# Own-key products of two batches on both row halves, ranks in another bank, a new order of the main loop, and contiguous final sums

### Which function is being tuned?

```python
h = tok_ref(x, mask, rel_dist, ...)            # embeddings, masked neighbour sums, w1, layernorm, silu, w2
h = h + attn_ref(layernorm(h), ...)            # allowed = (j < i) & (j % 2 == 1) | (i == j)
h = h + ffn_ref(layernorm(h), ...)             # top 2 of 16 experts, silu(x w1) * (x w2), then w3
```

### What does the change do?

The own-key operands of two batches now lie on partitions 0 to 63 and 64 to 127, and `own_key` multiplies them one behind the other, each on its half of the rows, after both batches of a pair have been attended; before, each batch's own product came right behind its `attend` and lay on partitions 0 to 63. The rank is written to `ps_g0` instead of `ps_g1`. The lists of TensorE, ScalarE, VectorE and (by one step) GpSimd are put in a new order. At the end the sums are formed in the contiguous `picked_out[0]` from a contiguous copy of the residual, in six chunks instead of five, and some `keep_streaming` matmuls are added around the expert stage's start. On VectorE `gate_first` and `slots` are each split, their first instruction becoming a step of its own (`gate_logits`, `slot_base`).

```diff
-        v_even = sb("v_even", [HALF, GB, H, DH + 1])
+        v_even = sb("v_even", [P, NP, H, DH + 1])
...
-        p_diag = sb("p_diag", [HALF, NP, 2 * H])
+        p_diag = sb("p_diag", [P, NP, H])
...
-        pv_even = sb("pv_even", [HALF, NP, 2 * H, DH + 1])
+        pv_even = sb("pv_even", [P, NP, H, DH + 1])
...
-        CUTS = [0, 20, 38, 52, 60, NB]
+        CUTS = [0, 8, 22, 38, 52, 60, NB]
...
+        base_rows = resid[:, 0:NB // 2, :, :].rearrange("p b i f -> p (b i) f")
...
-                sp.dma_start(tokens[:, at, :], resid[:, at, 0, :]).then_inc(resid_moved, 16)
+                sp.dma_start(tokens[:, at, :], picked_out[0][:, at, :]).then_inc(resid_moved, 16)
...
                 wait(pe, v_ready[3], g)
-                wait(pe, slot_ready, g - 1)
+                wait(pe, pick_step, 12 * (g - 2) + 1)
...
                 if i == 0:
                     wait(pe, gz_ready, g + 1)
+                    wait(pe, slot_ready, g - 1)
...
-                wait(pe, pv_ready[b // 2], g + 1)
                 for j in range(4):
-                    mm(ps_z[:, par, j * w:(j + 1) * w], probs_t[:, par, j, :], v_odd[:, b, j, :, :], start=(j == 0))
-                mm(ps_z[0:HALF, par, 0:4 * w], ident[0:HALF, 0:HALF],
-                   pv_even[:, b // 2, par * H:(par + 1) * H, :].rearrange("p h d -> p (h d)"),
-                   start=False).then_inc(z_done[b], 1)
+                    last = mm(ps_z[:, par, j * w:(j + 1) * w], probs_t[:, par, j, :], v_odd[:, b, j, :, :],
+                              start=(j == 0), stop=False)
+                last.then_inc(z_done[b], 1)
+
+            def own_key(g, p):
+
+                wait(pe, pv_ready[p], g + 1)
+                passed_by(pe)
+                for par in range(2):
+                    at = slice(par * HALF, (par + 1) * HALF)
+                    last = mm(ps_z[0:HALF, par, 0:H * (DH + 1)], ident[at, at],
+                              pv_even[at, p, :, :].rearrange("p h d -> p (h d)"), start=False)
+                last.then_inc(own_done, 1)
...
                 wait(pe, before_ready, g)
-                at = ps_g1[:, 384:384 + GB * NE]
+                if there(g, 2):
+                    wait(pe, gz_ready, g + 3)
+                    wait(pe, exp_ready, 3 * (g + 2) + 1)
+                else:
+                    wait(pe, v_ready[2], NG)
+                at = ps_g0[:, 384:384 + GB * NE]
...
+            values(0, 0)
             pe.wait_ge(dve_const, WO_AT)
 
             def body(g):
 
                 scores(g, 0)
                 diagonal(g)
-                values(g, 0)
+                values(g, 2)
                 values(g, 1)
                 if there(g, -1):
                     project_out(g - 1, 1)
-                values(g, 2)
+                if there(g, 1):
+                    tok_weighted(g + 1)
                 values(g, 3)
                 if there(g, 1):
-                    tok_weighted(g + 1)
+                    tok_neighbors(g + 1)
                 scores(g, 1)
-                turn_probs(g, 0)
-                if there(g, 1):
-                    tok_neighbors(g + 1)
-                attend(g, 0)
                 if there(g, -1):
                     gate_y(g - 1)
-                turn_probs(g, 1)
+                if there(g, 1):
+                    tok_z(g + 1)
+                turn_probs(g, 0)
                 if there(g, -1):
                     gate(g - 1)
                 if there(g, 1):
-                    tok_z(g + 1)
+                    h_bias(g + 1)
+                turn_probs(g, 1)
+                attend(g, 0)
                 attend(g, 1)
+                if there(g, 1):
+                    tok_w2(g + 1)
+                own_key(g, 0)
                 turn_probs(g, 2)
-                if there(g, 1):
-                    h_bias(g + 1)
+                if there(g, 2):
+                    tok_embed(g + 2)
                 turn_z(g, 0)
                 if there(g, 1):
-                    tok_w2(g + 1)
+                    turn_y(g + 1)
                 project_out(g, 0)
                 if there(g, -1):
                     rank(g - 1)
                 turn_probs(g, 3)
-                if there(g, 2):
-                    tok_embed(g + 2)
                 attend(g, 2)
-                if there(g, 1):
-                    turn_y(g + 1)
                 attend(g, 3)
                 if there(g, 1):
                     keys(g + 1, 0)
+                own_key(g, 1)
+                if there(g, 1):
                     keys(g + 1, 1)
+                    even_qk(g + 1, 0)
                 turn_z(g, 1)
                 if there(g, 1):
-                    even_qk(g + 1, 0)
                     even_qk(g + 1, 1)
+                    values(g + 1, 0)
...
-            keep_streaming(ps_g0[:], 58)
+            keep_streaming(ps_scores[:, 0, :], 67)
...
+                if isinstance(i, int) and i == 0 and q:
+                    keep_streaming(ps_g0[:], 2)
...
+                if isinstance(i, int) and i == 0:
+                    keep_streaming(ps_g1[:], 3 if q == 0 else 2)
...
             def body(g):
 
                 softmax(g, 0)
                 if there(g, -1):
-                    gate_squares(g - 1)
-                if there(g, 1):
-                    tok_wt(g + 1)
+                    gate_y(g - 1)
+                if there(g, 1):
+                    tok_exp(g + 1)
                 turn_probs(g, 0)
-                if there(g, -1):
-                    rstd(g - 1, ss_c, rs_c, c_stats, c_rstd, y2_ready)
-                if there(g, 1):
-                    tok_squares(g + 1)
-                values(g, 3)
-                if there(g, 1):
-                    rstd(g + 1, ss_a, rs_a, a_stats, a_rstd, z_ready)
-                if there(g, -1):
-                    gate_y(g - 1)
+                if there(g, 1):
+                    tok_sigmoid(g + 1)
                 turn_probs(g, 1)
+                own_softmax(g, 0)
                 softmax(g, 1)
                 if there(g, 1):
-                    tok_exp(g + 1)
-                    tok_sigmoid(g + 1)
-                turn_probs(g, 2)
-                turn_z(g, 0)
-                if there(g, 1):
                     h_squares(g + 1)
-                own_softmax(g, 1)
-                if there(g, 1):
                     set_resid(g + 1)
                     rstd(g + 1, ss_b, rs_b, b_stats, b_rstd, y_ready)
+                turn_probs(g, 2)
+                own_softmax(g, 1)
+                turn_z(g, 0)
                 if there(g, 2):
                     tok_nbr(g + 2)
                 if there(g, -1):
+                    high_weights(g - 1)
+                if there(g, 1):
+                    high_parts(g + 1)
+                    whole_y(g + 1)
+                if there(g, -1):
                     gap(g - 1)
                 turn_probs(g, 3)
-                if there(g, -1):
-                    high_weights(g - 1)
-                if there(g, 1):
-                    whole_y(g + 1)
-                    high_parts(g + 1)
+                if there(g, 1):
                     keys(g + 1, 0)
                     keys(g + 1, 1)
                     even_k(g + 1, 0)
+                turn_z(g, 1)
+                if there(g, 1):
                     even_k(g + 1, 1)
-                turn_z(g, 1)
-                if there(g, 1):
                     values(g + 1, 0)
+                    values(g + 1, 2)
                     values(g + 1, 1)
-                    values(g + 1, 2)
-                    own_softmax(g + 1, 0)
+                if there(g, 2):
+                    tok_wt(g + 2)
+                gate_squares(g)
+                if there(g, 1):
+                    values(g + 1, 3)
+                if there(g, 2):
+                    tok_squares(g + 2)
+                rstd(g, ss_c, rs_c, c_stats, c_rstd, y2_ready)
+                if there(g, 2):
+                    rstd(g + 2, ss_a, rs_a, a_stats, a_rstd, z_ready)
 
...
-                dve.tensor_tensor(p_diag[:, p, :].rearrange("p (b c r) -> p c b r", b=2, c=2), d,
-                                  by_bank(row_max[0:HALF, p, :]), ALU.subtract).then_inc(dsub_ready[p], 1)
+                for par in range(2):
+                    ins = dve.tensor_tensor(
+                        p_diag[par * HALF:(par + 1) * HALF, p, :].rearrange("p (c r) -> p c r", c=2),
+                        d[:, :, par, :], by_bank(row_max[0:HALF, p, :])[:, :, par, :], ALU.subtract)
+                ins.then_inc(dsub_ready[p], 1)
...
-                wait(dve, z_done[2 * p + 1], g)
-                dve.tensor_tensor(pv_even[:, p, :, :], v_even[:, 2 * p:2 * p + 2, :, :].rearrange("p b h d -> p (b h) d"),
-                                  bc(p_diag[:, p, :], DH + 1), ALU.mult).then_inc(pv_ready[p], 1)
+                wait(dve, own_done, 2 * g + p - 1)
+                dve.tensor_tensor(pv_even[:, p, :, :], v_even[:, p, :, :], bc(p_diag[:, p, :], DH + 1), ALU.mult).then_inc(pv_ready[p], 1)
 
             def denominators(g, p):
 
```

(140 more changed lines are left out.)

### What did one profiled run look like?

How to read it: one execution, slowest core, us unless ns; L and a number is a source line. 1 busy time by engine, 2 the same in 40 slices (tenths; PEclk the granted TensorE clock), 3 DMA queues, 4 the chain that set the end, 5 groups by cost and what they waited for, 6 DMA issues and landing times.

```text
span 709.7 us, 15544 instructions
## 1 busy us (share of the span) xinstructions
PE 584.8 (82%) x3930; PEld 449.2 (63%) x3931; DVE 409.0 (58%) x1099; ACT 355.1 (50%) x850; POOL 378.6 (53%) x485
## 2 busy tenths in 40 slices
PE   3698999999999999999999999788888878888700
PEld 2367777777767767767767767544776756667500
DVE  4745877866866866866866876541334333343305
ACT  1355675675675675675675676312333333333300
POOL 6521365465465456456456334261477777777750
PEclk9979999999999999999999999998689899798955
DMA  3920110110110110110110000012264222220029
GB/s 81 181 63 1 31 50 18 40 50 15 41 51 14 40 52 14 40 52 14 39 53 21 11 22 17 10 47 45 49 141 95 58 59 58 51 55 28 27 76 299
DMA packets 82259, 37.43 MB, mean 53 GB/s; under 512 B 62198, under 2 KB 74742, under 8 KB 82230
## 3 DMA queue, kind: packets, MB, share of 16 engines
q1 hardware_dynamic: 70502, 25.44, 16.0%
q0 software_dynamic: 8704, 9.06, 4.0%
q10 hardware_dynamic: 3024, 2.58, 1.6%
HBM read 22.73 MB, written 14.32 MB: 52 GB/s over the span
## 4 chain that ended last, share of the span: by engine, by line
PE 55%; DVE 15%; issue 12%; ACT 8%; POOL 5%; DMA 3%; DVEq 1%; SPq 0%; POOLq 0%; ACTq 0%
PE bank L621 18%; PE ps_scores L621 12%; PE ps_z L621 11%; PE bank L1002 3%; PE bank L797 3%; ACT v_odd L1165 3%; PE bank L979 2%; ACT v_even L1167 2%; POOL expert_out L611 2%; PE bank L819 2%; DVE parts_t L1503 2%; PE bank L719 1%; PE bank L669 1%; ACT parts_t L1139 1%; DMA ew_high<-expert_out 1%
## 5 line engine op out<-in xcount | busy, mean ns | idle before, releaser
L611 POOL DMA_INDIRECT expert_out<-y_rows,ends x144 | 139.4, 968 | 64.7 <-issue 40.4
L566 POOL DMA_INDIRECT sorted_rows<-rows,slot_u x128 | 131.0, 1023 | 51.4 <-issue 41.5
L453 POOL TENSOR_SCALAR one_hot<-ids_sb,atom_no 100x512 bf16<-100x512 int32 x16 | 25.8, 1612 | 113.7 <-PE bank L621 102.7
L621 PE MATMUL ps_z<-v_odd,probs_t 128*128 128x66 f32 x512 | 67.5, 275 | 1.2 <-ACT probs_t L1182 0.7
L621 PEld LDWEIGHTS ps_z<-v_odd,probs_t 128*128 128x128 f32 x512 | 62.1, 191 | 2.5 <-issue 1.3
L1165 ACT ACTIVATE v_odd<-bank 64x128 f32<-64x128 f32 x128 | 35.2, 275 | 38.0 <-PE bank L621 36.1
L1314 ACT ACTIVATE x_t<-bank 128x512 fp32r<-128x512 f32 x36 | 21.5, 598 | 56.8 <-PE bank L979 56.8
L621 PE MATMUL bank<-ew_sb,probs 128*128 x288 | 46.2, 313 | 1.2 <-ACT probs L1320 0.9
L1182 ACT ACTIVATE probs_t<-bank 128x512 f32<-128x512 f32 x64 | 38.1, 595 | 16.5 <-PE bank L797 14.8
L621 PEld LDWEIGHTS bank<-ew_sb,probs 128*128 128x128 f32 x288 | 42.3, 225 | 5.3 <-issue 2.8
L1780 DVE TENSOR_TENSOR g_sb<-probs_t,ps_scores 128x512 f32<-128x512 f32 x18 | 12.4, 687 | 52.5 <-ACT probs_t L1327 52.5
(11 more groups left out here) (256 smaller groups left out, 1468.7 us busy)
## 6 DMA issues: line engine op xcount, KB each, us to landing
pads<-sorted_rows SPq DMA_DIRECT2D x142, 33.0 KB, 1.8
rel_sb<-_fside_BSS_rel_dist_dram SPq DMA_DIRECT2D x32, 128.0 KB, 2.7
ids_sb<-in_x_dram SPq DMA_DIRECT2D x16, 200.0 KB
expert_out<-y_rows,ends POOLq DMA_INDIRECT x144, 2.2
ew<-in_L_ffn_w_dram SPq DMA_DIRECT2D x4, 512.0 KB, 10.4
sorted_rows<-rows,slot_u POOLq DMA_INDIRECT x128
out_dram<-resid SPq DMA_DIRECT2D x32, 64.0 KB, 2.2
resid<-out_dram ACTq DMA_DIRECT2D x1, 2048.0 KB, 14.1
```

What stands on the lines that cost most here:

```text
L453: pool.tensor_scalar(one_hot[:].rearrange("p b (two t) -> p b two t", two=2), ids_sb[:].rearrange("p b (t two) -> p b two t", two=2), atom ...
L566: pool.indirect_dma_start(sorted_rows, bass.IndirectOffsetOnAxis(ap=slot_u[:, k, b:b + 1], axis=0), rows[:, k, b, :], None).then_inc(rows_ ...
L611: pool.indirect_dma_start(expert_out, bass.IndirectOffsetOnAxis(ap=ends[:, q, u, 1:2].bitcast(U32), axis=0), y_rows[:, q, u, :], None).the ...
L621: return pe.matmul(out, lhsT, rhs, start=start, stop=stop, skip_group_check=True)
```

### How fast was the old version?

| what | us |
|---|---|
| span of the profiled execution (its own time 711.43) | 709.7 |
| TensorE matmuls busy | 584.8 |
| VectorE busy | 409.0 |
| ScalarE busy | 355.1 |
| GpSimd busy | 378.6 |
| stretch 110 to 450 (main loop): TensorE, VectorE, ScalarE, GpSimd busy of 340.0 | 309.78, 248.78, 227.41, 176.15 |
| stretch 545 to 660 (expert stage): TensorE busy of 115.0 | 98.00 |

### What was expected?

TensorE was taken to set the main loop's pace until VectorE's chain takes over; 711.4 less 19 (paired own-key products), 11 (shorter waits) and 2 (final sums) gave 679 us, between 663 and 696.

### Faster or slower?

New time over old: 1.064, so slower.

The changed kernel takes 756.89 us (median of four runs, 756.74 to 761.14) against 711.71 us before: a ratio of 1.064, with a 95% interval of 1.060 to 1.068. The profiled execution spans 755.0 us against 709.7.

The account below looks back on a forecast made before the run.

Parts of the forecast that it names:

- the sum: Whole kernel: 711.4 us less 19, 11 and 2 us, with the expert stage unchanged, giving 679 us.
- way to the other side: Main loop: a VectorE chain per period costs over 2 us beyond the saving; about 716 us, chance of slower 0.05.
- The pairing: Main loop, TensorE: own-key products of two batches overlap on both row halves, saving 1.2 us a group, 19 us in sixteen.
- The new order: Main loop: TensorE's waits on `zn`, `parts_t` and `v_even` shrink, 0.7 of 2.1 us a group, 11 us in all.
- the two terms: Main loop: overlapped own-key products, 1.2 us a group (19 us), and shorter TensorE waits, 0.7 us a group (11 us).
- The final sums: Kernel end: a first chunk of 8 blocks starts stores sooner and contiguous rows help them, saving 2 us.

### Why was the prediction wrong?

Forecast were 679 us and a gain of 32; measured was a loss of 45, 757 against 712 us.

**The main cause.** In the new order VectorE computes `y2`, the normalized rows for the gate, just when GpSimd does its mask product `weighted`. Alone `y2` takes 0.42 us, beside the 1.51 us of that product 2.04 us. That was so in twelve of sixteen groups, in every one in which the two overlapped. The transposes of `y2` come early in the new list of TensorE, so TensorE stood idle for about 1.7 us. Behind that gap the granted clock fell to its lower level for about 10 us, in eleven of those twelve groups, and a group took 30.72 us where it took 26.74 us with the clock up: 11 x 4.0 = 44 us. With one wait more on GpSimd, so that its product starts behind `y2`, nothing else changed, the kernel took 697.6 us. With eight matmuls in the gap whose result nobody reads, the coincidence left as it was, the clock stayed at 1.00 and it took 713.7 us. So 43 us of the 59 us between are the half clock and about 16 the late `y2` itself (or the matmuls that filled its gap).

On the coincidence the Trainium skill, "GPSIMD Engine Reference", section "Specifications", says that GpSimd shares its SBUF interfaces with VectorE and names Vector instructions with two SBUF inputs among those that contend. The trace agrees: both inputs of `y2`, `resid` and `rs_c`, lie in SBUF, and so do those of `pv_even`, which took 2.47 us instead of 0.42 beside the same GpSimd product when the pairing was tried alone.

**The durations that the sum was made of.** The prediction took each instruction's time from the kernel before and moved only its place. It read VectorE's work as slack. `y2` is 0.42 us only as long as GpSimd does no such product at the time; before, that product ended 0.8 us ahead of it, by the chance of the order. This is the step that failed in the main: the sum has a term for waits that the new order shrinks and none for a wait that it makes. The new wait for `y2` stood at nothing in it; it measured 1.7 us a group, and with the half clock behind it the coincidence cost 59 us (756.9 against 697.6 us).

**The clock.** The prediction took the clock of the loop, 1.00, as given. Before, no wait in a period was above 0.7 us, and it held. The prediction did name a way to the other side, a VectorE chain that costs over 2 us a group more than the pairing returns, at about 716 us. With the coincidence in place but the clock held, the kernel took 713.7 us, near that figure; the clock, which no sentence of it counted, came on top. The figure of 716 us does not follow from its own terms: 2 us in each of sixteen groups are 32 us, and 711.4 + 32 - 11 - 2 is 730 us, so the nearness is luck.

**The pairing.** Two batches' own-key products on both row halves were said to take 1.2 us a group off TensorE, and so off the period. The mechanism was right: the passes went from 328 to 167 ns each, eight of them from 2.6 to 1.3 us. The step that failed here is the one from TensorE's busy time to the period. The pairing put alone into the old order left the period at 26.9 to 27.1 us at full clock (26.55 before), with TensorE busy 0.95 us less: the time went into waits for ScalarE's and VectorE's results. And the kernel lost time (739.8 us), as the coincidence then hit `pv_even` in five groups.

**The new order.** It was said to shrink the waits by 0.7 us a group, and the two terms together to give 1.9 us. With the coincidence removed the period is 25.71 us, 0.84 less than before, under half of the two terms, and the kernel gains 14 us of the 32 forecast. Of the 0.84 us, TensorE's idle time gives 0.59 us (2.32 to 1.73 us a group), near the 0.7 us forecast for the waits, and its busy time only 0.26 us (24.24 to 23.98 us), where the pairing was to give 1.2. As the own-key passes themselves became 1.3 us shorter, the other matmuls of a group took about 1 us more; why is open. Nor does any run show what the new order does without the pairing: it was not tried alone.

**The final sums.** For the contiguous sums 2 us were forecast. From the last expert store's start to the end it is 22.4 instead of 24.0 us in the changed kernel, but 23.2 to 23.5 us in the four runs made from it. So the gain is 0.5 to 1.6 us, and the forecast somewhat too high.

**What stays open.** Why the clock fell in almost every group of the changed kernel is not settled. It is not the length of the gap alone: with GpSimd's product out of the way and `y2` made late by other work on VectorE, gaps of 1.44 us brought it down in three of twelve groups, and gaps of 1.84 us in four; those kernels took 726.4 and 734.0 us. In the changed kernel itself one gap of 1.63 us had no fall behind it. Nor is it the coincidence alone, since with the gap filled the clock held. The moment at which a gap comes may matter; that was argued and not tried, but the traces have a hint of it, as the falls come at even distances: in the changed kernel ten of them 30.72 us apart, which is the period, and with gaps of 1.44 us in every group three of them 109.2 us apart, about four periods. With the pairing alone in the old order and no coincidence the clock fell in every fourth group, although the waits of those groups were no longer than those of the others (0.65 and 0.52 us); there three falls came 112.6 us apart, four periods again. A second candidate is the sum of a group's idle time: in the three kernels whose clock held through the loop of the profiled execution TensorE was idle for 1.4 to 2.3 us of a group, and in the five where it fell for 2.9 to 3.8 us of a group at full clock. No run separates the two.

The Trainium skill, "TensorE: Matmul & The Clock Gate", section "What's actually happening", has the clock set by how busy TensorE has been of late. The run with eight matmuls in the gap agrees: the clock was 1.00 throughout the loop, with the coincidence still there.

### What carries over to other kernels?

When an order is changed, look in each engine's timeline at what will run beside what, above all elementwise instructions of VectorE and GpSimd that both read two SBUF tensors: in these runs the VectorE instruction kept its time only apart from the other. A wait that keeps an engine with slack (here GpSimd, 53% busy before) out of the way can be worth more than the change itself. And a TensorE that is kept busy by a tight order can lose its clock to one new wait of 1.7 us; the granted clock by group is to be looked at before any chain of waits.

### What was not expected of the hardware?

An instruction of VectorE took five to six times its time beside a GpSimd product of 1.5 us: `y2` 2.04 us instead of 0.42, `pv_even` 2.47 us instead of 0.42. Whenever it had begun, it ended 0.29 to 0.30 us after the product, as if it could not go on until the other was done. GpSimd's product was as long as ever (1.51 us). The VectorE instruction had begun first each time, by 0.17 to 0.40 us for `y2` and by 0.63 to 0.67 us for `pv_even`, which is more than its own 0.42 us: a product whose record starts a little later can still hold it up. With `y2` out of the way, `z_tok`, which reads one of its operands from PSUM, ran beside the same product at its usual 0.42 us.

One idle stretch of 1.73 us on TensorE was followed by about 10 us at half clock, though TensorE had been busy without a visible wait for 1.5 us before the fall and stayed so behind it.
